# Splitting the expert weights ahead of the first expert tile instead of during the first eight tiles

## What was changed

- Experts 0 to 3 are split at the end of stage one, experts 4 to 7 at the start of stage two, ahead of the first tile. The first tile waits until all eight are split; the splits inside the tiles are gone.
- Raw weights lie two places behind their parts instead of one, so the high part of expert e waits for e - 1 low parts instead of e. Experts 6 and 7 use two staging buffers, loaded at the start of stage two as before.
- Two patch buffers move to the front of the shared region, and the two product buffers of the last window lie in place 1 instead of place 7.

```diff
@@ shared
+EARLY = 4
@@ split_high
-            wait(act, w_low, e)
+            wait(act, w_low, e - 1)
             nc.scalar.mul(w_all[:, e, 0, :], raw, WSCALE).then_inc(w_high, 1)
@@ stage one
+            xb = [in_slab(f"patches{u}", [128, 2, KC * TI]) for u in range(2)]
             wp_sb = in_slab("wp_sb", [128, KC, D])
...
-            xb = [in_slab(f"patches{u}", [128, 2, KC * TI]) for u in range(2)]
...
-            prodL = [w_all[:, E - 1, u, 0:2 * SLICES[0][1] * D].bitcast(fp32) for u in range(2)]
+            prodL = [w_all[:, 1, u, 0:2 * SLICES[0][1] * D].bitcast(fp32) for u in range(2)]
...
                 for e in range(1, E - 2):
-                    load_w(sp, e, raw_at(e + 1), w_loaded[1])
+                    load_w(sp, e, raw_at(e + 2), w_loaded[1])
...
                 act.wait_ge(w_loaded[0], 64)
                 split_high(act, 0, raw0)
+                act.wait_ge(w_loaded[1], 64 * (E - 3))
+                for e in range(1, EARLY):
+                    split_high(act, e, raw_at(e + 2))
...
                 split_low(dve, 0, raw0)
+                for e in range(1, EARLY):
+                    split_low(dve, e, raw_at(e + 2))
@@ stage two
-            wstage = sb("wstage", [128, WROW])
+            wstage = [sb(f"wstage{n}", [128, WROW]) for n in range(2)]
...
-            AHEAD = 2
...
-                return wstage[:, :] if e == E - 1 else raw_at(e + 1)
+                return wstage[e - E + 2][:, :] if e >= E - 2 else raw_at(e + 2)
...
-                act.wait_ge(w_loaded[1], 64 * (E - 3))
-                for e in range(1, AHEAD):
+                for e in range(EARLY, E):
+                    if e == E - 2:
+                        act.wait_ge(w_loaded[2], 128)
                     split_high(act, e, raw_of(e))
...
-                        if first_body(i) and t + AHEAD < E:
-                            if t + AHEAD == E - 2:
-                                act.wait_ge(w_loaded[2], 128)
-                            split_high(act, t + AHEAD, raw_of(t + AHEAD))
...
-                for e in range(1, AHEAD):
+                for e in range(EARLY, E):
                     split_low(dve, e, raw_of(e))
...
-                        if first_body(i) and t + AHEAD < E:
-                            split_low(dve, t + AHEAD, raw_of(t + AHEAD))
...
-                    if first_body(i):
-                        pe.wait_ge(w_low, t + 1)
+                    if first_body(i) and t == 0:
+                        pe.wait_ge(w_low, E)
```

## The computation

```python
for k in range(TOP_K):                        # TOP_K = 2, E = 8, D = 192, H = 512
    ik = idx[:, k]
    onehot = ik[:, None] == jnp.arange(E)[None, :]
    pos = jnp.cumsum(onehot, axis=0) - 1
    posk = jnp.take_along_axis(pos, ik[:, None], axis=1)[:, 0]
    keep = posk < capacity
    buf = jnp.full((E, capacity), N, dtype=jnp.int32)
    buf = buf.at[ik, posk].set(jnp.arange(N, dtype=jnp.int32), mode='drop')
    xg = xpad[buf]
    h = jnp.einsum('ecd,edh->ech', xg, W1)
    act = h[..., :H] * jax.nn.silu(h[..., H:])
    ye = jnp.einsum('ech,ehd->ecd', act, W2)
    ...
    out = out.at[buf.reshape(-1)].add((w_buf[..., None] * ye).reshape(E * capacity, D), mode='drop')
```

## The kernel as it stood

| | |
|---|---|
| time, median of 3 runs | 1472.23 us (1465.93 to 1474.36) |
| the profiled execution's own time | 1466.77 us |
| its span | 1465.0 us |
| mean granted TensorE clock | 0.906 of full speed |
| TensorE busy | 1208.3 us (82%) |
| VectorE busy | 1018.7 us (70%) |
| GpSimd busy | 685.6 us (47%) |
| ScalarE busy | 464.6 us (32%) |

### Its profile

The page is one execution under the profiler, slowest core; times in us unless marked ns, Lnnn a source line. Parts: engine busy times, 40 slices in busy tenths (PEclk is TensorE's granted clock), DMA queues, the critical chain, the costliest instruction groups (busy, mean ns, idle before and its releaser), DMA issues. The chain is left out here.

```text
span 1465.0 us, 30800 instructions
## 1 busy us (share of the span) xinstructions
PE 1208.3 (82%) x8700; PEld 1012.8 (69%) x8701; DVE 1018.7 (70%) x2367; ACT 464.6 (32%) x1197; POOL 685.6 (47%) x530
## 2 busy tenths in 40 slices
PE   6998988988989898841740278999999999999995
PEld 5776767776757676631430267988888898898895
DVE  4117959999999999996855367666666666666663
ACT  2011222323332132312031344444444444444442
POOL 1000221766666566755466324454554544455454
PEclk9998999998989899875765679999999999999998
DMA  9994553665656463629321524544444444444442
GB/s 321 398 322 127 140 164 90 174 172 159 176 164 170 115 179 96 162 76 268 103 60 51 132 33 52 66 59 61 65 57 62 59 60 61 58 65 57 62 60 28
DMA packets 215171, 175.31 MB, mean 120 GB/s; under 512 B 121864, under 2 KB 198694, under 8 KB 215104
## 3 DMA queue, kind: packets, MB, share of 16 engines
q1 hardware_dynamic: 170128, 115.36, 32.0%
q0 software_dynamic: 34720, 34.38, 14.5%
q10 hardware_dynamic: 10256, 24.73, 4.6%
HBM read 69.24 MB, written 88.47 MB: 108 GB/s over the span
## 5 line engine op out<-in xcount | busy, mean ns | idle before, releaser
L1233 POOL DMA_INDIRECT out<-yb,meta x182 | 297.6, 1635 | 339.6 <-DMA out<-yb,meta 200.8
L1017 PE MATMUL bankK<-normedT,conv_w 128*128 128x333 f32 x864 | 277.5, 470 | 0.0
L128 POOL DMA_INDIRECT expert_inputs<-slot_rows,slots x176 | 231.8, 1317 | 85.3 <-issue 59.9
L1306 DVE TENSOR_TENSOR hidden<-silu,bankU 128x256 f32<-128x256 f32 x364 | 153.1, 421 | 154.0 <-PE bankU L1346 98.5
L1262 ACT ACTIVATE silu<-bankG 128x256 f32<-128x256 f32 x364 | 139.2, 384 | 306.6 <-PE bankG L1346 306.6
L1017 PEld LDWEIGHTS bankK<-normedT,conv_w 128*128 128x128 f32 x864 | 169.1, 202 | 77.7 <-issue 12.2
L1359 PE MATMUL bankY<-expert_weights,hidden_high 128*128 x728 | 179.8, 247 | 0.8
L1360 PE MATMUL bankY<-expert_weights,hidden_high 128*128 x728 | 179.8, 247 | 0.0
L1361 PE MATMUL bankY<-expert_weights,hidden_low 128*128 x728 | 179.6, 247 | 0.0
L709 DVE TENSOR_TENSOR prod<-window_values,kb 128x960 f32<-128x960 f32 (+1 forms) x135 | 167.9, 1253 | 3.6
L727 DVE TENSOR_TENSOR hidden_group<-hidden_group,prod 128x960 f32<-128x960 f32 (+1 forms) x135 | 169.0, 1252 | 0.5
(11 more groups left out here) (162 smaller groups left out, 2304.2 us busy)
## 6 DMA issues: line engine op xcount, KB each, us to landing
patches<-in_x SPq DMA_DIRECT2D x16, 1536.0 KB, 8.6
expert_inputs<-prod ACTq DMA_DIRECT2D x6, 3430.0 KB, 23.5
token_rows<-rowbuf SPq DMA_DIRECT2D x32, 492.0 KB
window_values<-token_rows SPq DMA_DIRECT2D x32, 264.0 KB, 5.5
hidden_group<-token_rows SPq DMA_DIRECT2D x32, 264.0 KB, 7.0
window_values<-token_rows SPq DMA_DIRECT2D x32, 192.0 KB, 5.7
kb<-token_rows SPq DMA_DIRECT2D x32, 148.5 KB, 4.7
token_rows<-rowbuf SPq DMA_DIRECT2D x32, 148.0 KB
```

Source lines behind the costliest of these rows:

```text
L128: nc.gpsimd.indirect_dma_start(out=xslots[:, :], out_offset=bass.IndirectOffsetOnAxis(ap=idx[g % 2][:, k, r:r + 1], axis=0), in_=xrow[g % ...
L1017: mm = T_.matmul(bankK[(u + t) % 2][:, 0:L], conv_w[:, t // 2, k, :], qT[u][:, t, k:k + L], start=(k == 0), stop=(k == K - 1))
L1233: nc.gpsimd.indirect_dma_start(out=out[:, :], out_offset=bass.IndirectOffsetOnAxis(ap=meta[t % NMETA][:, c, 0:1], axis=0), in_=yb[v][:, c, ...
L1306: V.tensor_tensor(hf[j % 2][:, :], sg[j % 2][:, :], bankU[j][:, 0:TS], ALU.mult)\
```

## On the chip

New time over old: 0.989, so faster.

| | before | after |
|---|---|---|
| median | 1471.97 us (4 runs, 1465.93 to 1474.36) | 1454.78 us (4 runs, 1453.47 to 1456.04) |
| ratio | | 0.989, 95% interval 0.9869 to 0.991 |
| span of the profiled execution | 1465.0 us | 1451.7 us |
| mean granted TensorE clock | 0.906 | 0.908 |

The account below looks back on a forecast made before the run. GpSimd's row scatters were taken to bound the kernel up to the expert stage's first matmul, then the first eight tiles with their splits; -22 us and +11 us gave -11 us, so 1461 us, range 1451 to 1471 us.

Parts of the forecast that it names:

- the two opposed terms: First eight tiles: 22 us gained by taking the splits out; beside the scatters: 11 us lost by moving them there.
- the reason given for the gain: First eight tiles: six splits leave them; the excess was silu waits of 17.3 us, a lower TensorE clock and short waits.
- The gain in the first eight tiles: Start of the expert stage: without the six splits, 6.5 tiles take 42.4 us instead of 65.6 us; 22 us taken.
- The price before the stage boundary: End of stage one: three more VectorE splits each hold up one GpSimd scatter, delaying the boundary by about 5.5 us.
- The price behind the boundary: Start of stage two: a net three more VectorE splits delay the last scatter by about as much, 5.5 us.
- The new wait for all eight experts: Before the first tile: all splits end by about 825 us, before the rows arrive, so the wait adds nothing.
- The rival in the prediction: Around the stage boundary: back-to-back splits keep GpSimd out, costing about 24 us, time about 1474 us; no separate chance given.

## Review

### Why the prediction came out as it did

The forecast was 1461 us, 11 us less, in a range of 1451 to 1471 us; measured were 1454.78 us, 17.2 us less. The direction and the two opposed terms were right, and two sizes were off, both to the good side; the reason given for the gain was incomplete. Measured from a mark just ahead of the change, the profiles give 25.9 us gained and 6.7 us lost, 19.1 us together; the medians differ by 17.2 us, and the interval of their ratio reaches from 13 to 19 us, so 19.1 us lies at its edge, and no row explains the last 2 us.

**The main cause.** The kernel became faster because ScalarE no longer waits for the preceding VectorE split among the first tiles. Before, the raw weights of an expert lay in the place of the next expert's two fp16 parts, so the high part of expert e could be written only when the low part of expert e - 1 had been made from the raw data lying there. With two places between them the place is already free. ScalarE sat idle for about 3.5 us in five of the first tiles, then split for 2.55 us, and only then came the silu that the next up projection needs; TensorE waited 17.3 us for it in all. A kernel that has only the distance of two places, with the splits still in the tiles, ran in 1453.08 us against 1472.45 us, as good as the whole change; putting back that single wait, with all else left, gave 1472.69 us against 1474.05 us, ratio 0.9992 (0.9978 to 1.0005). In the whole change the splits have left the tiles altogether, and the wait has left with them. Moving them without the new distance was not run, so what that alone would give is open.

**The gain in the first eight tiles** was taken as 22 us, from 6.5 tiles in 65.6 us against 6.53 us for a steady tile. It was 25.9 us: the eight tiles took 77.2 us and then 51.3 us. The estimate counted only 6.5 of the eight tiles, found 23 us in them and took 22. It rightly divided the excess into waits for the silu and a lower clock: in the profile TensorE's waits of 17.3 us are gone, and its busy time over these tiles fell from 59.4 to 50.9 us for the same matmuls. Before the change TensorE was busy for 7.0 to 8.4 of every 10 us from 840 to 880 us, and its granted clock there was 0.66 to 0.83; after it, TensorE pauses for under 0.5 us in these tiles, and only the first 3.8 us are at half speed (1.2 GHz). The clock went with the waits: it was 0.96 over these tiles with the wait taken away alone, and 0.84 with it put back. What the prediction didn't see is where the waits came from. It put the excess down to the splits that stand in the tiles, so that the splits had to leave them. With the splits of the tiles cut to 16 columns the excess went by 25.1 us, but with full splits in their tiles and only the wait gone it went by 19.7 us. The splits as such cost 5.4 us, about 0.9 us for each of the six experts.

**The price before the stage boundary** was put at 5.5 us, one long scatter for each VectorE split. A scatter is the indirect DMA by which GpSimd writes 128 token rows to their experts' table; the boundary is the barrier between the two stages. The price was 5.2 us (22.64 less 17.45 us), by the mechanism forecast: three more scatters of 2.70 us instead of 0.97 us. With the VectorE splits of experts 1 to 7 cut to 16 columns and those of ScalarE in full, the boundary went back to 17.45 us. The Trainium skill (SBUF — State Buffer, section Who interferes with whom) states that a VectorE instruction with two SBUF inputs contends with a GpSimd instruction that reads SBUF, and the same page, in its rules for kernel authors, that the second of the two to issue blocks until the first has finished. The trace agrees for a scatter behind a split (2.70 us, ending 0.85 us after the split). It doesn't for a split behind a scatter: one that began 0.05 us behind took its usual 3.09 us, and here the measurement decides.

**The price behind the boundary** was put at 5.5 us as well, and was 1.6 us (23.90 us from the boundary to the first matmul, against 22.35 us). This term was mis-sized. It counted three more splits among the scatters there; only one more, expert 5's, held a scatter up (2.70 us instead of 0.97 us). The loads of experts 6 and 7 landed only 14.9 us after the boundary, so that their splits came level with the last scatter or behind it. Which it is depends on a microsecond: in a like kernel, in which tiles wait only for their own weights, the split came first, and the first matmul was 2.1 us later.

**The new wait for all eight experts** was taken to add nothing, since the weights would be ready by about 825 us, 38.3 us after expert 0's split began. They were ready 46.3 us after it, at 838.76 us in the new trace, 8 us later than assumed, and came last. That it still added nothing is in part luck: by the same distance as before from the start of the last scatter (826.52 less 820.01 us, 6.5 us), the token rows would have allowed the start at 839.1 us, no earlier than the 839.00 us measured. Letting each tile wait for its own weights brought nothing. The profile's chain of waits, which leads through the weight loads, names one of two ways that end together.

**The rival in the prediction**, that splits back to back keep GpSimd out altogether, is refuted: at each seam between two splits one scatter gets in.

**What the moving of the splits is worth.** Over the distance alone it saves 6.2 us in the first eight tiles (57.5 less 51.3 us) and costs 6.6 us before them (46.5 less 39.9 us to the first matmul), together nothing. From the start of expert 0's VectorE split to the ninth tile it took 117.0 us before, 97.8 us with the whole change, and 97.4 us with the distance alone.

### What to carry to other kernels

When a buffer is filled in place and two engines work on it in turn, look at which instruction waits for which, before moving the work: one more place of distance, for one more staging buffer, gave 19 us here, and moving the work gave nothing on top. A large instruction in the way is not the same as a long time in the way; the idle time ahead of it in the profile tells the two apart, and taking back the wait alone is the run that proves it. Work moved into an idle stretch of its own engine isn't free when another engine's chain ends that stretch: price it by the rows in which the two already overlap.

### What the runs showed of the hardware

- A GpSimd indirect DMA of 128 rows takes 0.97 us, and 2.70 us when it begins 1.24 us into a VectorE split of 3.09 us with two SBUF inputs; it ends 0.85 us after the split does. What is held up seems to be only a point near its start: three splits back to back took 9.09 us in all, though a scatter ran on into each of them, and a scatter that began 0.05 us ahead of a split took its usual 0.97 us.
- ScalarE's splits of 2.55 us (one SBUF input) and the weight loads beside the scatters left them at 0.97 us.
- The same stage one reached expert 0's VectorE split after 786.7 us in one profiled execution and after 792.9 us in another (the kernel before, and the one with the splits of its tiles cut short), so two profiles can differ by several microseconds ahead of a change; times counted from that split to the first matmul agreed within 0.2 us in the four kernels that split only expert 0 there.
